# Sixteen weight-block sums on GpSimd tied to lo passes, and another order of ScalarE's blocks

**Profile.** How to read it: one execution, slowest core, us unless ns; L and a number is a source line. 1 busy time by engine, 2 the same in 40 slices (tenths; PEclk the granted TensorE clock), 3 DMA queues, 4 the chain that set the end, 5 groups by cost and what they waited for, 6 DMA issues and landing times.

```text
span 212.8 us, 4146 instructions
## 1 busy us (share of the span) xinstructions
PE 191.0 (90%) x1631; PEld 166.0 (78%) x1631; DVE 147.5 (69%) x326; ACT 97.2 (46%) x223; POOL 101.1 (47%) x114
## 2 busy tenths in 40 slices
PE   7999990009999999999999999999999999999994
PEld 3869870006988888889988988799889888888883
DVE  1776999998478586799479547995697429544631
ACT  4556240001254422987407717876057367822640
POOL 3578999980000000469404714496035333980650
PEclk9999998555999999999999999999999999999999
DMA  6999000000000000200000002000000020000002
GB/s 197 387 407 400 3 6 0 0 0 0 0 0 3 0 3 0 99 5 0 3 0 0 3 0 99 3 0 5 2 0 3 0 99 3 0 3 0 0 28 74
DMA packets 3907, 9.75 MB, mean 46 GB/s; under 512 B 432, under 2 KB 1328, under 8 KB 3888
## 3 DMA queue, kind: packets, MB, share of 16 engines
q1 hardware_dynamic: 3312, 8.44, 10.4%
q10 hardware_dynamic: 576, 1.05, 1.4%
HBM read 7.39 MB, written 2.10 MB: 45 GB/s over the span
## 4 chain that ended last, share of the span: by engine, by line
PE 77%; DVE 15%; ACT 5%; issue 1%; DVEq 0%
PE hid L1030 35%; PE hid L952 10%; PE aux L1083 10%; DVE norms_var_eps L612 9%; PE hid L1018 4%; PE aux L997 3%; PE aux L875 3%; PE aux L898 3%; ACT r L480 2%; PE aux L1123 2%; PE hid L917 2%; DVE h_lo L701 2%; PE aux L910 2%; DVE diff_T L755 1%; ACT h_hi L506 1%; PE hid L1101 1%
## 5 line engine op out<-in xcount | busy, mean ns | idle before, releaser
L417 POOL TENSOR_TENSOR h_lo<-diff_T,h_hi 128x512 f16<-128x512 f32 x18 | 20.8, 1163 | 32.7 <-ACT diff_T L500 32.7
L952 PE MATMUL hid<-h_hi,W 128*128 128x256 f16 x128 | 18.0, 288 | 16.8 <-DVE h_lo L701 16.8
L411 POOL TENSOR_TENSOR T_lo<-diff_T,T_hi 128x512 f16<-128x512 f32 x24 | 27.0, 1162 | 11.0 <-ACT T_hi L486 11.0
L405 POOL TENSOR_TENSOR h_lo<-r,h_hi 128x512 f16<-128x512 f32 x6 | 6.9, 1158 | 52.8 <-ACT h_hi L506 52.8
L952 PEld LDWEIGHTS hid<-h_hi,W 128*128 128x128 f16 x128 | 13.2, 104 | 19.4 <-DVE h_lo L701 17.2
L1030 PE MATMUL hid<-T_hi,S 128*128 128x256 f16 x144 | 21.6, 273 | 0.0
L1030 PE MATMUL hid<-T_lo,S 128*128 128x256 f16 x144 | 21.6, 273 | 0.0
L612 DVE TENSOR_SCALAR norms_var_eps<-norms_mean_var 128x4 f32<-128x4 f32 (+1 forms) x5 | 20.4, 4082 | 0.0
L426 ACT ACTIVATE norms_log<-norms_mean_var,eps 128x4 f32<-128x4 f32 (+1 forms) x4 | 1.2, 297 | 40.2 <-DVE norms_mean_var L604 40.2
L498 ACT ACTIVATE h_hi<-diff_T 128x512 f16<-128x512 f32 x18 | 11.3, 628 | 15.4 <-DVE diff_T L767 15.3
L1018 PE MATMUL hid<-nT_hi,W 128*128 128x256 f16 x96 | 18.3, 273 | 0.0
(11 more groups left out here) (171 smaller groups left out, 453.5 us busy)
## 6 DMA issues: line engine op xcount, KB each, us to landing
k_sb<-k SPq DMA_DIRECT2D x3, 512.0 KB, 7.9
xT_sb<-xT SPq DMA_DIRECT2D x3, 512.0 KB, 12.2
x_sb<-x SPq DMA_DIRECT2D x3, 512.0 KB, 11.4
out<-x_sb SPq DMA_DIRECT2D x3, 512.0 KB, 2.6
xT_sb<-xT SPq DMA_DIRECT2D x2, 256.0 KB, 5.8
out<-x_sb SPq DMA_DIRECT2D x4, 128.0 KB, 1.9
wfc_bfc_sb<-wfc_bfc ACTq DMA_DIRECT2D x1, 384.0 KB, 7.1
wkT_sb<-wkT ACTq DMA_DIRECT2D x1, 256.0 KB, 3.6
```

The costliest lines, as they stand in the source:

```text
L411: nc.gpsimd.tensor_tensor(lo[:, pair(q)], diff[name][:, pair(q)], hi[:, pair(q)], ALU.subtract).then_inc(operand_lo[name], 1)
L417: nc.gpsimd.tensor_tensor(h2[1][at], total[name][:, pair(u)], h2[0][at], ALU.subtract).then_inc(out_lo[name], 1)
L952: return nc.tensor.matmul(bank(part, KH + m)[:, 0:width], W1[:, m // NF, k, m % NF * P:(m % NF + 1) * P], h1[i][:, k], start=(k == 0 and i ...
```

**Timings so far.**

- median of 3: 215.25 us (214.4 to 215.29)
- profiled execution, own time: 214.63 us
- its span: 212.8 us
- TensorE (PE) busy: 191.0 us, 90% of the span
- VectorE (DVE) busy: 147.5 us, 69%
- GpSimd (POOL) busy: 101.1 us, 47%
- ScalarE (ACT) busy: 97.2 us, 46%

**Computes.**

```python
x = x + tanh(g_xattn[0]) * xattn(layernorm(x), ctx_1024, mask, Wq, bq, Wk, bk, Wfc, bfc)
x = x + tanh(g_ffn[0]) * ffn(layernorm(x), k0, k1, k2, s0, s1, s2)

def ffn(x, k0, k1, k2, s0, s1, s2):        # k: booleans, w = +1 or -1
    h = concatenate([x, -x], axis=-1)
    h = relu(s0 * (h @ w(k0))) * 2         # 512 -> 1024
    h = relu(s1 * (h @ w(k1))) * 2         # 1024 -> 1024
    return s2 * (h @ w(k2))                # 1024 -> 256
```

**Patch.** Each of the sixteen sums on GpSimd now waits until `lo_done` has reached a given count: the first four for lo passes 12 to 15 of chunk 0's first half (counted from 0; the waits are for 13 to 16 passes), the next four for every second pass of the first layer of its second half, and the last eight for the passes of the second layer of that half. What is summed, and the order, stay. In `transformed_chunk` ScalarE takes the first block of r12 ahead of the second hi copy of r11, and the small `root` ops come after B22 instead of ahead of it.

```diff
--- before.py
+++ after.py
@@ -383,20 +383,20 @@
             pool.wait_ge(W1_act_done, len(ACT_PIECES))
             pool.wait_ge(W1_done, 2 * KH - len(ACT_PIECES))
             first, second = W1[:, 0], W1[:, 1]
-            for k in range(KH // 2):
-                nc.gpsimd.tensor_tensor(S["S1"][:, k], second[:, k], second[:, KH // 2 + k],
-                                        ALU.add).then_inc(S_done["S1"], 1)
-            for k in range(KH // 2):
-                pool.wait_ge(S_done["S1"], k + 1)
-                nc.gpsimd.tensor_tensor(S["S2"][:, k], S["S1"][:, k], first[:, k],
-                                        ALU.subtract).then_inc(S_done["S2"], 1)
-            for k in range(KH // 2):
-                nc.gpsimd.tensor_tensor(S["S3"][:, k], first[:, k], second[:, k],
-                                        ALU.subtract).then_inc(S_done["S3"], 1)
-            for k in range(KH // 2):
-                pool.wait_ge(S_done["S2"], k + 1)
-                nc.gpsimd.tensor_tensor(S["S4"][:, k], first[:, KH // 2 + k], S["S2"][:, k],
-                                        ALU.subtract).then_inc(S_done["S4"], 1)
+            sums = [("S1", second[:, 0:KH // 2], second[:, KH // 2:], ALU.add),
+                    ("S2", S["S1"], first[:, 0:KH // 2], ALU.subtract),
+                    ("S3", first[:, 0:KH // 2], second[:, 0:KH // 2], ALU.subtract),
+                    ("S4", first[:, KH // 2:], S["S2"], ALU.subtract)]
+            beside = [KH + NF + k for k in range(NF)] + [HB + 2 * k + 1 for k in range(NF)] + \
+                     [HB + KH + m for m in range(KH)]
+            for j, (name, a, b, op) in enumerate(sums):
+                for k in range(KH // 2):
+                    pool.wait_ge(lo_done, beside[j * KH // 2 + k] + 1)
+                    if name == "S2":
+                        pool.wait_ge(S_done["S1"], k + 1)
+                    if name == "S4":
+                        pool.wait_ge(S_done["S2"], k + 1)
+                    nc.gpsimd.tensor_tensor(S[name][:, k], a[:, k], b[:, k], op).then_inc(S_done[name], 1)
 
             for c in range(1, NC):
                 hi, lo = operand["B11"]
@@ -500,18 +500,23 @@
                         nc.scalar.activation(total[name][:, pair(u)], total[name][:, pair(u)],
                                              ACT.Relu).then_inc(total_relu[name], 1)
 
-                for q in range(Q):
-                    relu_block(r11, "B11", q).then_inc(relu_done, 1)
+                def first_hi(q):
+
                     act.wait_ge(relu_done, 4 * (c - 1) + q + 1)
                     nc.scalar.activation(operand["B11"][0][:, pair(q)], r11[:, pair(q)],
                                          ACT.Copy).then_inc(operand_hi["B11"], 1)
-                for q in range(Q):
-                    relu_block(r12, "B12", q).then_inc(relu_done, 1)
-                if n is not None:
-                    root(queries, n, both)
+
+                relu_block(r11, "B11", 0).then_inc(relu_done, 1)
+                first_hi(0)
+                relu_block(r11, "B11", 1).then_inc(relu_done, 1)
+                relu_block(r12, "B12", 0).then_inc(relu_done, 1)
+                first_hi(1)
+                relu_block(r12, "B12", 1).then_inc(relu_done, 1)
                 for name in ("B22", "B21"):
                     for q in range(Q):
                         relu_block(operand[name][0], name, q).then_inc(operand_hi[name], 1)
+                    if n is not None and name == "B22":
+                        root(queries, n, both)
                 difference_hi("T2")
                 keep_first_product(0)
                 difference_hi("T3")
```

**Outcome.** The kernel now needs 8.6% less time.

| | before | after |
|---|---|---|
| median | 215.27 us (214.4 to 216.33, 4 runs) | 196.81 us (196.46 to 196.98, 4 runs) |
| ratio, 95% interval | | 0.9138 (0.9095 to 0.9181) |
| profiled execution, own time | 214.63 us | 196.93 us |
| its span | 212.8 us | 195.1 us |
| TensorE (PE) busy | 191.0 us (90%) | 188.6 us (97%) |

The account below looks back on a forecast made before the run. The prediction took VectorE's `norms_var_eps`, held 19.78 us beside GpSimd's gapless sums, to bound the kernel where the change acts. Its terms: 215.25 - 16.84 - 2.38 + 0.6 - 0.4 = 196.2 us, range 194.8 to 198.6.

Parts of the forecast that it names:

- All of the 16.84 us of idle time go: TensorE's idle time while lo passes queue behind `norms_var_eps`: lo pass 9 done near 30.5, before TensorE asks at 31.47; 16.84 us saved.
- VectorE cannot start the op while GpSimd runs SBUF sums without a gap: VectorE's `norms_var_eps`, 19.78 us long: held by GpSimd's back-to-back sums; after the change at most until the conversions end, 29.56 us.
- The clock gives back 2.38 us: TensorE behind the idle time: 48 matmuls fall from 7.62 us to 5.24 at full clock, 2.38 us saved.
- What is added: single waits for a sum, mostly hidden, 0.6 us: VectorE's small scale and normalising ops: each may wait up to one sum, 1.12 us, mostly hidden behind TensorE; 0.6 us allowed.
- ScalarE's order takes a wait of 0.18 us out of each of three chunks: TensorE ahead of the first product: the 0.18 us wait goes in three chunks, at most 0.5 us, 0.4 counted.
- The rival, a hold that has another cause than the sums and stays (218.6 us): VectorE's hold stays and spread sums delay about three ops on TensorE's path by 1.12 us each: 218.6 us; slower: 0.015.

**Why the prediction was right, and what stays open.**

The main cause of the 18.5 us: before, one VectorE op of 128x2 elements, `norms_var_eps`, was kept from running for 19.78 us while GpSimd ran the W2 conversion and then sixteen sums without a gap. VectorE's lo passes, which write the lo part of a group and free its PSUM bank, stood behind the op; TensorE ran out of banks, idled for 16.84 us, and then took 7.62 us at a reduced clock for 48 matmuls that take 5.24 us at the full one. With the waits on lo passes GpSimd stops after the conversion, and the op ends there, after 2.06 us. That the run without a gap is the cause is shown by a kernel that only adds one gap, behind the first sum: it took 201.52 us, beside 214.9 for the kernel before.

Point by point:

- *All of the 16.84 us of idle time go, since the first sum waits for the thirteenth lo pass, which comes behind the op.* Right: TensorE's matmul behind the lo pass has no idle time ahead of it, and with the sums' waits alone the kernel took 197.41 us (ratio 0.9181).
- *VectorE cannot start the op while GpSimd runs SBUF sums without a gap.* Right for this op. With the sums in their old place and a single gap behind the first one the op ended after 3.19 us and the kernel took 201.52 us; with sixteen one-input copies in place of the sums, which last half as long, it was held until the last of them ended (11.41 us) and the kernel took 206.85 us. It is not right as a rule for every op: with only the first sum held back and the other fifteen behind it without a gap, each small VectorE op waited for one sum (1.17, 1.12, 1.01 us), and the kernel took 200.01 us. The prediction claimed the hold for this one op and priced the others at one sum each, which these waits agree with; why they differ it did not say.
- *The clock gives back 2.38 us.* Right: the 48 matmuls that took 7.62 us behind the idle time take 5.24 us, and the strip of the granted clock no longer falls.
- *What is added: single waits for a sum, mostly hidden, 0.6 us.* The mechanism was right, the size was short. The small op `row_scale` lasts 1.18 us beside one sum, and TensorE has no idle time for it; but the sum released by the fourteenth lo pass of chunk 0's second half meets the four `xn` ops (they normalise the rows) that follow this very pass, and TensorE waits 0.94 us. The 0.34 us above the allowance are over half of what the sum of the prediction, 196.2 us, lacks against the measured 196.81; the rest is within the spread of the runs.
- *ScalarE's order takes a wait of 0.18 us out of each of three chunks, of which 0.4 us are counted.* The size was right, the count was not: the wait stood in two chunks, and TensorE's waits ahead of the first products fall from 0.4 us in all to 0.0. The times do not resolve it: with the sums' waits alone the ratio was 0.9181 (0.914 to 0.9222), with ScalarE's order too 0.9138 (0.9095 to 0.9181).
- *The rival, a hold that has another cause than the sums and stays (218.6 us),* is refuted by the single gap between two of the sums, which ended the hold.

The Trainium skill, page "SBUF — State Buffer", section "Who interferes with whom", says of GpSimd and a VectorE instruction in a two-port mode, which `tensor_scalar` can enter: "Whoever issues first gets the shared pair for the whole instruction; the other **fully blocks** (not throttle)". `row_scale`, a `tensor_scalar` beside one sum, agrees with it: it lasted until 0.03 us behind the end of that sum. The 19.78 us hold does not: it spans a conversion and sixteen sums, so the op was passed over at the end of at least sixteen instructions, and there the measurement decides.

Open is why this one op was passed over time and again when others, as close to a run without gaps, got in at the first boundary. Three ideas were tried and fell. Issued about 0.9 us later, in the middle of the W2 conversion, it was still held, for 18.90 us. With that conversion cut into four short pieces it was held for 20.25 us. Started only after the lo pass ahead of it was complete, it was held for 19.69 us. What all held cases share is that the op was already waiting when GpSimd went without a gap from the W2 conversion into the sums; every op that waited for one sum only came up beside a sum. This is an observation, not a cause: with W2 moved behind the first four sums a gap of 0.15 us opened and the op slipped in there (198.06 us), which doesn't decide it.

The trace of the kernel before has one more case. The same instruction for another tensor, of the same shape, came up in the middle of thirteen conversions of W1 that GpSimd ran without a gap:

```profile
17.98 9.75 POOL L378 TENSOR_SCALAR W<-k_sb,weight_scale 128x512 f16<-128x512 uint8 x13
...
23.52 0.48 DVE L612 TENSOR_SCALAR queries_var_eps<-queries_mean_var 128x2 f32<-128x2 f32 x1
```

It lasted 0.48 us, less than one conversion (0.75 us). So a run without a gap does not by itself keep an op out to its end, and neither the kind of the VectorE op nor its shape decides it.

**What to carry to other kernels.**

A tiny VectorE op with a duration of many microseconds is a wait that counts as busy: look at what GpSimd ran until the moment it ended, and whether there was a gap. Where GpSimd has a long run of work that nobody needs soon, break it up: one wait of about 0.1 us within the run took back 13.4 of 18.5 us here, and tying the pieces to events of the other engines most of the rest. Choose events behind which VectorE does not at once run a small op or a normalising one from SBUF to SBUF (`norms_var_eps`, `norms_newton`, `out_scale`, `row_scale`, `xn` here), as each such meeting costs up to one GpSimd op. Not every op on SBUF data is one of these: with fifteen sums back to back the two batch-norm ops on `x_sb` took 0.75 us, as they do with GpSimd idle.

**What the runs showed of the hardware.**

- A run of GpSimd operations without a gap held one VectorE op (`tensor_scalar`, 128x2 f32, SBUF to SBUF) for 18.90 to 20.25 us in four kernels, and for 11.41 us when the run was shorter; a gap of 0.1 to 0.15 us was enough to let it in.
- The same op and others like it, coming up beside a sum of a run just as dense, lasted 0.7 to 1.2 us: to the end of the sum that was running. Beside a run of thirteen W1 conversions the same instruction lasted 0.48 us.
- Lo passes, which read PSUM and one SBUF tensor, lasted 0.41 to 0.43 us each, beside sums or not.
- A sum that came up 0.16 us behind the start of the first `xn` op lasted 1.25 us instead of 1.15. It looks as if here GpSimd waited; nothing tested it.
